# Three adjacency layers of a graph network: weights applied first, 512-column products, a transposed input, stacking by way of DRAM

### What does this kernel compute?

```python
# layer 0: attention with 8 heads of 32, masked by adj
q, k = split_heads(h @ Wq.T + bq), split_heads(h @ Wk.T + bk)      # likewise v
attn = softmax(where(mask, -inf, einsum('bhqd,bhkd->bhqk', q, k) * scale))
out0 = merge(einsum('bhqk,bhkd->bhqd', attn, v)) @ Wo.T + bo
# layer 1
mi, mj = x @ Wi.T, x @ Wj.T
out1 = deg[None, :, None] * (mi + b) + einsum('ij,bjo->bio', a, mj)
# layer 2: one attention head whose logits are e_src[:, None] + e_dst[None, :]
# layer 3: four such heads, then one more (W_out), then a feed-forward
Wh = einsum('bnf,hfo->bhno', x, W)
f1, f2 = einsum('bhno,ho->bhn', Wh, a[:, :O]), einsum('bhno,ho->bhn', Wh, a[:, O:])
e = leaky(f1[..., :, None] + f2[..., None, :])
h = elu(einsum('bhnm,bhmo->bhno', softmax(where(adj > 0, e, NEG_INF)), Wh))
x = layernorm(x + out)          # after each layer
```

### Which lines change?

- Input: the host also lays out a transposed x. It is loaded from DRAM, and the four transposes of x on TensorE go. Its low part is made by GpSimd in place of VectorE.
- Stacking: the high and low parts of queries and keys are written to DRAM (four transfers), and read back into the stacked tiles (six). Before, 24 transfers went from SBUF to SBUF.
- Layer 1: x1 is multiplied by both weight matrices side by side (`b_z`, 512 columns), then the second half by the adjacency. The plain product `b_yi` and the split product `b_yj` go.
- Layer 3: x3 is multiplied by the weights of two heads at a time (`c_wh`, 512 columns), and the attention mixes the result. The product `c_head` behind each mix goes. The logits' row terms come from one short product in rows (`cf`), and one float32r matmul per head spreads them; before, diagonals were built by ScalarE (`c_diag`) and spread by plain matmuls.
- ELU: Relu and Exp on ScalarE and one VectorE operation; before, Exp and two VectorE operations.
- Layer norm: epsilon is added by GpSimd. Gamma is folded into the norm's operations.
- Setup: the folds of the layer 3 vectors are spread over the scores of graphs 0 and 1. Before, VectorE did all of them before the first scores.
- The table of places is new. The last stream's steps on TensorE stand at 500 to 544, and stood at 410 to 443.

```diff
-        ("x", 0, 39, 16, 12, None, None),
-        ("q", 0, 49, 23, 23, None, 3),
-        ("k", 0, 53, 26, 26, None, 100),
-        ("scores", 0, 105, 33, 34, None, None),
+        ("x", 0, None, None, 6, 3, 3),
+        ("q", 0, 12, 22, 26, None, 0),
+        ("k", 0, 18, 24, 29, None, 1),
+        ("scores", 0, 31, 33, 43, None, None),
...
-        ("ffn2", 0, 443, 421, None, 418, None),
+        ("ffn2", 0, 544, 548, None, 519, None),
...
-            def stack(dst, parts, low_set, stacked):
+            def park(dst, parts, parked):
                 def step(g, _):
-                    sp.wait_ge(low_set.sem, low_set.at(g))
+                    for n, (part, part_set) in enumerate(parts):
+                        sp.wait_ge(part_set.sem, part_set.at(g))
+                        sp.dma_start(dst[n], part[:].rearrange("p c n -> p (c n)").bitcast(F32)).then_inc(parked.sem, 16)
+                return step
+
+            def stack(g, _):
+                for src, dst, parts, parked, stacked in ((q_parked, a_qs, (0, 1, 0), q_out, q_stacked),
+                                                         (k_parked, a_ks, (0, 0, 1), k_out, k_stacked)):
+                    sp.wait_ge(parked.sem, parked.at(g))
                     for r, part in enumerate(parts):
-                        for j in range(HG):
-                            sp.dma_start(dst[r * DH:(r + 1) * DH, j:H0:HG, :].bitcast(F32),
-                                         part[j * DH:(j + 1) * DH, :, :].bitcast(F32)).then_inc(stacked.sem, 16)
-                return step
+                        sp.dma_start(dst[r * DH:(r + 1) * DH, :, :, :].rearrange("p j c n -> p j (c n)").bitcast(F32),
+                                     src[part].rearrange("(j p) e -> p j e", p=DH)).then_inc(stacked.sem, 16)
...
-                turn(bk_as, a_x).then_inc(xT_in.sem, 1)
...
+            def wide_product(dst, lhs_parts, rhs_parts, m):
+                pairs = [(a, b) for i, a in enumerate(lhs_parts) for j, b in enumerate(rhs_parts) if i + j < 2]
+                flat = dst[:, :, :].rearrange("p a b -> p (a b)")
+                for n, (k, (a, b)) in enumerate((k, pair) for k in range(2) for pair in pairs):
+                    last = pe.matmul(flat, a[:, k, m * P:(m + 1) * P], b[:, k, :, :].rearrange("p a b -> p (a b)"),
+                                     start=(n == 0), stop=(n == 2 * len(pairs) - 1))
+                return last
+
+            def b_z(g, m):
+                if m == 0:
+                    pe.wait_ge(x1T_low_set.sem, x1T_low_set.at(g))
+                else:
+                    pe.wait_ge(z_set.sem, z_set.at(g, m - 1))
+                wide_product(bk_b, (x1T_h, x1T_l), (w1_h, w1_l), m).then_inc(z_in.sem, 1)
+
             def b_near_(g, _):
-                split_product(bk_b, (x1_h, x1_l), (adjT,)).then_inc(near_in.sem, 1)
-
-            def b_yi(g, _):
-                product(bk_b, b_xT, w1i).then_inc(yi_in.sem, 1)
-
-            def b_yj(g, _):
-                split_product(bk_b, (b_near_h, b_near_l), (w1j_h, w1j_l)).then_inc(yj_in.sem, 1)
+                split_product(bk_b, (adjT,), (b_z_h, b_z_l)).then_inc(near_in.sem, 1)
...
+            def c_wh(g, q):
+                pair = slice(q // NC * 2, q // NC * 2 + 2)
+                wide_product(bk_cm, (x3T_h, x3T_l), (w3_h[:, :, pair, :], w3_l[:, :, pair, :]), q % NC).then_inc(wh_in.sem, 1)
 
             def c_scores(g, h):
-                spread(bk_cs[:, 0, :], c_diag[:, :, h, :]).then_inc(cs_in.sem, 1)
+                pe.matmul(bk_cs[:, 0, :], row_of[:, h, :], c_rows[:], start=True, stop=True).then_inc(cs_in.sem, 1)
...
-                split_product(bk_cm, (x3_h, x3_l), (c_pT_h[:, h % 2], c_pT_l[:, h % 2])).then_inc(cm_in.sem, 1)
-
-            def c_head(g, h):
-                pe.wait_ge(cm_set.sem, cm_set.at(g, h))
-                split_product(bk_cm, (w3_h[:, :, h, :], w3_l[:, :, h, :]), (c_mix_h, c_mix_l)).then_inc(ch_in.sem, 1)
+                split_product(bk_cm, (wh_h[:, :, h, :], wh_l[:, :, h, :]), (c_pT_h[:, h % 2], c_pT_l[:, h % 2])).then_inc(cm_in.sem, 1)
...
+                act.activation(c_e[:, 0], bk_cm[:], ACT.Relu, scale=-1.0).then_inc(cr_set.sem, 1)
+                act.wait_ge(cr_set.sem, cr_set.at(g, h))
+                act.activation(c_e[:, 1], c_e[:, 0], ACT.Exp, scale=-1.0).then_inc(ce_set.sem, 1)
...
-                    ("a", "k"): after(ak, fold_b, fold_c), ("a", "scores"): a_scores,
+                    ("a", "k"): after(ak, fold_b), ("a", "scores"): a_scores_first,
```

More of the change, by code:

```diff
@@ L84 @@
-        ("norm", 0, None, 127, None, None, None),
+        ("x", 0, None, None, 6, 3, 3),
+        ("q", 0, 12, 22, 26, None, 0),
+        ("k", 0, 18, 24, 29, None, 1),
+        ("v", 0, 24, None, 37, None, 2),
+        ("scores", 0, 31, 33, 43, None, None),
+        ("scores", 1, 34, 36, 46, None, None),
+        ("normalise", 0, None, 38, None, 14, None),
+        ("scores", 2, 36, 41, 51, None, None),
+        ("normalise", 1, None, 42, None, 16, None),
+        ("turn", 0, 39, None, 49, None, None),
@@ new lines @@
+        ("scores", 3, 41, 46, 103, None, None),
+        ("normalise", 2, None, 47, None, 17, None),
+        ("turn", 1, 43, None, 101, None, None),
+        ("scores", 4, 46, 49, 105, None, None),
+        ("normalise", 3, None, 53, None, 22, None),
+        ("turn", 2, 49, None, 104, None, None),
+        ("scores", 5, 48, 54, 111, None, None),
+        ("normalise", 4, None, 59, None, 100, None),
+        ("turn", 3, 52, None, 108, None, None),
+        ("scores", 6, 51, 100, 113, None, None),
@@ new lines @@
+        ("normalise", 5, None, 103, None, 102, None),
+        ("turn", 4, 101, None, 117, None, None),
+        ("mix", 0, 105, None, None, 111, 104),
+        ("scores", 7, 55, 106, 120, None, None),
+        ("normalise", 6, None, 111, None, 105, None),
+        ("turn", 5, 110, None, 119, None, None),
+        ("normalise", 7, None, 115, None, 107, None),
+        ("turn", 6, 113, None, 122, None, None),
+        ("turn", 7, 116, None, 124, None, None),
+        ("mix", 1, 120, None, None, None, None),
@@ L85 @@
+        ("out", 0, 147, 155, 131, 201, None),
+        ("norm", 0, None, 208, None, None, None),
     ],
     "b": [
[L87 to L91, removed]
-        ("x2", 0, None, None, None, None, None),
-        ("f", 0, None, 214, 216, 216, None),
-        ("scores", 0, 245, 217, 220, None, None),
@@ L95 @@
[L95 to L98, removed]
+        ("x", 0, 242, 252, 300, 220, None),
+        ("z", 0, 254, 302, 310, None, None),
+        ("z", 1, 303, 307, 314, None, None),
+        ("near", 0, 307, 313, None, 306, None),
+        ("norm1", 0, None, 316, None, None, None),
+        ("x2", 0, None, None, None, None, None),
+        ("f", 0, None, 318, 328, 308, None),
@@ L99 @@
+        ("scores", 0, 321, 325, 334, None, None),
+        ("turn", 0, 328, 337, 339, None, None),
+        ("mix", 0, 332, None, 342, None, None),
+        ("out", 0, 337, 343, None, 318, None),
+        ("norm2", 0, None, 356, None, None, None),
     ],
     "c": [
[L101 to L105, removed]
@@ new lines @@
+        ("wh", 0, 404, 412, 416, None, None),
+        ("wh", 1, 411, 417, 421, None, None),
+        ("wh", 2, 417, 423, 427, None, None),
+        ("wh", 3, 425, 429, 435, None, None),
+        ("scores", 0, 408, 414, 423, None, None),
+        ("scores", 1, 414, 419, 430, None, None),
+        ("normalise", 0, None, 420, None, 409, None),
+        ("scores", 2, 419, 427, 436, None, None),
+        ("normalise", 1, None, 426, None, 410, None),
+        ("turn", 0, 422, 428, 433, None, None),
@@ new lines @@
+        ("scores", 3, 427, 430, 441, None, None),
+        ("normalise", 2, None, 431, None, 412, None),
+        ("turn", 1, 429, 432, 438, None, None),
+        ("mix", 0, 430, 434, 440, None, None),
+        ("normalise", 3, None, 435, None, 413, None),
+        ("turn", 2, 433, 439, 444, None, None),
+        ("mix", 1, 435, 440, 445, None, None),
+        ("turn", 3, 438, 444, 447, None, None),
+        ("mix", 2, 440, 445, 450, None, None),
+        ("mix", 3, 445, 450, 502, None, None),
@@ L124 @@
+        ("join", 0, 450, 457, 507, 423, None),
     ],
     "d": [
[L126 to L130, removed]
-        ("ffn2", 0, 443, 421, None, 418, None),
-        ("norm3", 0, None, 430, None, 422, None),
-        ("norm4", 0, None, 438, None, None, 501),
+        ("scores", 0, 500, 504, 515, None, None),
@@ L134 @@
+        ("turn", 0, 509, 509, 518, None, None),
+        ("mix", 0, 515, 521, 525, None, None),
+        ("x", 0, 523, None, 532, 515, None),
+        ("ffn1", 0, 526, None, 548, None, None),
+        ("ffn2", 0, 544, 548, None, 519, None),
+        ("norm3", 0, None, 551, None, 521, None),
+        ("norm4", 0, None, 558, None, None, 505),
     ],
@@ L202, in build @@
         deg_bias = sb("deg_bias", [P, NC, D])
[L203 removed]
+        w2, wf1, wf2 = (sb(n, [P, DC, D]) for n in ("w2", "wf1", "wf2"))
```

(135 more changed lines are left out.)

281 lines of the change are left out of this document (117 added, 164 removed).

### What did one profiled run look like?

The page is one execution under the profiler, slowest core; times in us unless marked ns, Lnnn a source line. Parts: engine busy times, 40 slices in busy tenths (PEclk is TensorE's granted clock), DMA queues, the critical chain, the costliest instruction groups (busy, mean ns, idle before and its releaser), DMA issues.

```text
span 2013.5 us, 41882 instructions
## 1 busy us (share of the span) xinstructions
PE 1788.4 (89%) x12560; PEld 1588.4 (79%) x12560; DVE 1613.1 (80%) x5244; ACT 1242.6 (62%) x3499; POOL 999.8 (50%) x1512
## 2 busy tenths in 40 slices
PE   2578999999999999999999999999999999999874
PEld 2458888888888888888888888888888888888763
DVE  5246888888888888888888888888888888888853
ACT  2345776666667766666776666667766666776441
POOL 0234456554555555555556554555564554565431
PEclk8779999999999999999999999999999999999987
DMA  6111111111111111111111111111111111111000
GB/s 175 38 37 38 24 28 40 42 36 42 36 34 27 33 42 42 36 42 36 27 27 39 42 36 42 36 37 27 30 42 42 36 42 36 31 26 32 6 6 11
DMA packets 85610, 74.61 MB, mean 37 GB/s; under 512 B 14273, under 2 KB 85313, under 8 KB 85441
## 3 DMA queue, kind: packets, MB, share of 16 engines
q1 hardware_dynamic: 85568, 74.11, 15.4%
HBM read 15.34 MB, written 8.39 MB: 12 GB/s over the span
## 4 chain that ended last, share of the span: by engine, by line
PE 57%; DVE 19%; ACT 11%; issue 9%; POOL 2%; DVEq 1%; SPq 1%; DMA 0%; ACTq 0%; POOLq 0%
PE bk_cm L441 12%; PE bk_b L432 6%; PE bk_d L432 6%; PE bk_d L610 6%; PE bk_cm L610 6%; PE bk_as L441 4%; ACT c_p L722 4%; ACT a_p L708 4%; DVE a_s L955 4%; PE bk_at L425 3%; DVE c_s L1010 3%; PE bk_ao L432 3%; PE bk_as L486 3%; DVE c_s L1015 2%; PE bk_at L441 2%
## 5 line engine op out<-in xcount | busy, mean ns | idle before, releaser
L1144 POOL TENSOR_TENSOR norm_rstd<-norm_ve,minus_half 128x2 f32<-128x2 f32 x160 | 113.6, 716 | 606.8 <-DVE norm_ve L920 606.8
L1159 POOL TENSOR_SCALAR a_p<-a_p,a_inv 128x256 f32<-128x256 f32 x512 | 283.4, 567 | 161.6 <-DVE a_inv L961 161.6
L955 DVE CUSTOM_DVE_ANT_0 a_s<-bk_as,neg 128x256 f32<-128x256 f32 x512 | 195.8, 419 | 110.6 <-PE bk_as L486 92.4
L708 ACT ACTIVATE a_p<-a_s,a_max 128x256 f32<-128x256 f32 x512 | 254.6, 502 | 37.1 <-DVE a_max L955 37.1
L1159 POOL TENSOR_SCALAR c_p<-c_p,c_inv 128x256 f32<-128x256 f32 x256 | 128.8, 516 | 124.0 <-DVE c_inv L1050 124.0
L425 PE MATMUL bk_at<-ident,a_p 128*128 128x128 f32 x1024 | 160.7, 280 | 21.1 <-POOL a_p L1159 15.1
L441 PE MATMUL bk_cm<-c_mix_h,w_h 128*128 128x256 f32 x512 | 157.9, 308 | 21.9 <-DVE c_mix_l L1059 21.8
L722 ACT ACTIVATE c_p<-c_s,c_nm 128x256 f32<-128x256 f32 x320 | 159.4, 501 | 29.2 <-DVE c_s L1015 29.2
L682 ACT ACTIVATE a_pT<-bk_at 128x512 f32<-128x512 f32 x256 | 151.4, 592 | 36.1 <-PE bk_at L425 34.9
L486 PE MATMUL bk_as<-a_ks,a_qs 96*128 96x256 f32 x512 | 124.1, 325 | 53.1 <-DVE a_max L955 17.7
L441 PE MATMUL bk_cm<-c_pT_h,x_h 128*128 128x256 f32 x512 | 158.3, 309 | 6.1 <-DVE c_hT L1067 3.3
(11 more groups left out here) (193 smaller groups left out, 5948.0 us busy)
## 6 DMA issues: line engine op xcount, KB each, us to landing
a_qs<-a_qh SPq DMA_DIRECT2D x256, 64.0 KB, 2.0
a_ks<-a_kh SPq DMA_DIRECT2D x256, 64.0 KB, 2.0
a_x<-in_x_dram SPq DMA_DIRECT2D x32, 256.0 KB, 2.7
a_qs<-a_ql SPq DMA_DIRECT2D x128, 64.0 KB, 2.0
a_ks<-a_kl SPq DMA_DIRECT2D x128, 64.0 KB, 2.0
out_dram<-c_out SPq DMA_DIRECT2D x32, 256.0 KB, 2.2
c_hT<-in_a_dram SPq DMA_DIRECT2D x1, 1024.0 KB, 9.0
w<-in_Wout_dram SPq DMA_DIRECT2D x1, 1024.0 KB, 10.7
```

Of the source, the lines that this page charges most:

```text
L708: last = act.activation(a_p[:, h % 2, m, :], a_s[:, h % 2, m, :], ACT.Exp, bias=a_max[:, h % 2, m:m + 1], scale=-1.0, accum_out=a_sum[:, h ...
L955: last = dve.tensor_tensor_reduce(a_s[:, h % 2, m, :], bk_as[:, m, :], neg[:, m, :], -SCALE, HUGE, ALU.add, ALU.min, a_max[:, h % 2, m:m + 1])
L1144: pool.tensor_tensor(n.rstd[:], n.ve[:], minus_half[:], ALU.pow).then_inc(n.rstd_ready.sem, 1)
L1159: last = pool.tensor_scalar(p[:, m, :], p[:, m, :], inv[:, m:m + 1], 1.0, ALU.mult, ALU.mult)
```

### How fast was the old version?

| | before |
|---|---|
| time, median of 3 (lowest to highest) | 2017.02 us (2014.89 to 2018.33) |
| profiled execution: time / span | 2015.29 us / 2013.5 us |
| TensorE matmuls busy | 1788.4 us, 89% (12560 instructions) |
| VectorE busy | 1613.1 us, 80% |
| ScalarE busy | 1242.6 us, 62% |
| GpSimd busy | 999.8 us, 50% |
| granted TensorE clock, mean | 0.973 |
| DMA packets / bytes | 85610 / 74.61 MB |

### What happened to the run time?

Run time went down by 4.2%.

| | before | changed |
|---|---|---|
| time, median of 4 (lowest to highest) | 2017.67 us (2014.89 to 2020.66) | 1934.33 us (1924.20 to 1936.05) |
| ratio, 95% interval | | 0.9576 (0.9541 to 0.9612) |
| span of the profiled execution | 2013.5 us | 1934.2 us |
| matmul instructions | 12560 | 11024 |

A forecast was written before the change was run, and what follows sets the result against it. The prediction took TensorE's own work to bound the kernel in mid-span (busy 59.52 of 63 us). Its terms summed to 2017 - 78 - 10 + 15 = 1944 us, 8 times in 10 between 1900 and 1990.

The forecast's parts named there:

- the removed work: TensorE's own work in layers 1 and 3 and the transposes of x: 2.45 us less a graph, 78 us over 32 graphs.
- layer 1: TensorE per graph: loses the plain product and 12 matmuls, gains 12 wide ones, -0.45 us.
- layer 3: TensorE per graph: loses 48 matmuls, 16 spreads, some 8 tiny ones; gains 24 wide and some small ones, -1.5 us.
- the transposes of x: TensorE per graph: four transposes of x go, -0.5 us.
- The 512-column matmul: Layers 1 and 3 on TensorE: estimated pitch 0.23 us, slightly under two narrow ones of 0.12 us.
- the transfers, at a share of 0.18, bound nothing: Mid-span: DMA transfers, at a share of 0.18, were claimed to bound nothing, so they got no term.
- The folds taken off the way to the first scores: Start of the kernel: moving the folds away should give back about 10 us.
- The one iteration more of depth: Last stream moves from four iterations behind to five; one more partly filled iteration, put at +15 us.
- The rival: Loop of waits grows longer than TensorE's work, over a microsecond more an iteration, about 2060 us; slower given 0.06.
- The second half of the rival: The rival's other example of a loop of waits: Relu then Exp before a bank is free; no size of its own.

### Why was the prediction right, and where its terms were not?

**The main cause.** TensorE has less work of its own, and it sets the period. Over 16 periods in mid-span the time from each matmul's start to the next, idle time left out, adds up to 54.5 us a period before, and to 50.85 us in a variant of the changed kernel in which TensorE never waits (its reads into the stacked tiles are issued early, from fixed data). There each microsecond of it counts: 20 matmuls added to each graph (2.4 us) lengthened the period by 2.4 us and the kernel by 77.1 us. In the changed kernel itself, which does wait, the same 20 cost 38 us. The prediction had put 2.45 us a graph for the removed work, 78 us in all; that step was right in kind, and the end came out near its sum, 1934.33 us against 1944 us. That it came so near is in part luck, as larger terms that it left out cancelled.

**The terms of the work.** Work fell by 3.7 us a period, not by 2.45 us. With each stretch from one matmul's start to the next put down to the first of the two, layer 1 lost 0.6 us (0.45 was forecast), layer 3 lost 1.7 us (1.5), and the transposes of x 0.4 us (0.5), which leaves 1.0 us in steps that the change didn't touch. With the stretch put down to the second, the three lost 0.4, 2.6 and 0.5 us, and 0.1 us is left. So the total is measured, and its split is not. The 512-column matmul, for which no row of before had a price, was put at 0.23 us and took 0.23 us.

**The waits.** The prediction left them out, as if they stayed as they were. In truth two large terms nearly cancelled. The scattered waits of the kernel before, five of 0.3 to 1.1 us in each period and two or so far shorter, 3.5 us together, are gone. In their place came one wait ahead of the first scores, 2.8 us a period, and a spell at half clock behind most of these, which costs 1.8 us a period: 58.0 - 3.5 - 3.7 + 2.8 + 1.8 = 55.4 us, the measured period. How much of the 3.5 us is due to the new order of steps and how much to the shorter chains in layers 1 and 3 was not taken apart, nor was the new order run with the old products.

**The step that failed: "the transfers, at a share of 0.18, bound nothing".** That share of the DMA engines' time is a mean over all steps, and the scores wait for one path: the parts of queries and keys are made, written to DRAM and read back, and the last of these reads is issued 10.8 us after the query product and lands some 6 us later. TensorE has other steps for 15.0 us between the query product and the scores; the path takes 17.9 us. With the six reads issued 8.5 us earlier, from data that was there, the same bytes and the same landing times cost nothing: the kernel took 1790.83 us in place of 1934.33 us, TensorE was busy without a gap from 300 to 1500 us, and the clock stayed at 2.4 GHz there. The DMA engines were full while the reads ran in both kernels (shares of 1.05 and 1.03), so it is the late start that costs, and not the full engines by themselves. The path and the half clock behind it cost 143.5 us, 1.7 times what the change gave.

**Was the way by DRAM the mistake, then?** No. With the old 24 transfers from SBUF to SBUF put back in the new order, the kernel took 2118.68 us, slower than before the change. Each issue takes 0.6 us on one queue, all 24 took 15 us, and the wait grew to 7.9 us. So beside the new order the ten transfers count for 184 us, and the prediction gave them nothing. They shorten a path on which the kernel before had no wait in mid-span.

**The start.** The folds taken off the way to the first scores were to give 10 us. With them put back, the kernel took 1937.41 us, which can't be told from 1934.33 us, though the first graph was stored 9 us later. The one iteration more of depth was put at +15 us. The first store came 23.2 us later than before, and the last five intervals with the end of the span took 35 us less. A single term for depth does not describe that. The first graphs also waited for the stacked keys (36 us in four waits in the first 290 us), and the clock was at half for 92 us of the first 300, against 75 us before. With the early reads the first store came 26 us sooner, and the half clock was 72 us. Why the end is 35 us shorter was not looked into.

**The rival** had a loop of waits with the DRAM round trip in it grow past TensorE's work and end at 2060 us. Its mechanism is there, in the wait for the round trip; its size was wrong, as wait and half clock cost 4.6 us a period where the work and the scattered waits that went give 7.2 us. With the old stacking its direction would have been right, at 2118.68 us. The second half of the rival, Relu and Exp before a bank is free, does not show: TensorE never waits for it in mid-span.

**The width.** Two narrow matmuls in place of each wide one cost some 4 us in all. By the count of matmuls, what helps is that weights come first, so that layer 1 needs one split product of wide matmuls in place of a plain and a split one, and that layer 3's logits need one matmul a head in place of four instructions, and not the 512 columns.

### What carries over to other kernels?

A mean share of the DMA engines says nothing about a transfer that one step waits for: look up when the last transfer is issued, how long its landing takes while the others are in line, and when the consumer would start. Nor is a stretch of full DMA engines a cost by itself: issued 8.5 us earlier, the same burst cost nothing here. When TensorE's work is cut in a software pipeline, every fixed delay beside it comes closer to being the limit, and a wait can cost more than its length, as the clock falls behind it (2.8 us of wait and 1.8 us of half clock here). Ten large transfers by way of DRAM can beat 24 direct ones, because each issue takes its time on the queue.

### What was not expected of the hardware?

- A wait of TensorE of 2.0 to 3.5 us once in 55 us was enough for half clock at 21 of 25 of them: 92 us at 1.2 GHz in 1,400 us, and 44 us where the waits were 2.1 us on average. The length alone did not decide: a wait of 2.01 us had its spell and one of 2.92 us had none. With waits of 7.9 us the mean clock fell to 0.901, and without them the mid-span was at 2.4 GHz.
- Of six reads of 256 KB from DRAM in line, the first three landed in 4.1 us and the last three in 6.3 us. A write of the same size took 2.1 to 2.4 us, and 3.9 to 4.8 us where the six reads had been issued ahead of it.
